# Attention on one core: TensorE takes each step's K, V or W_o group before the turn of probabilities; tail and remainder tile reordered

## The chip, the cores and the metric

One core of a Trainium2 chip runs one program. The metric is device time in microseconds, the median of several runs; a profile of one further execution shows what each engine did.

## The reference, cut to what matters

Four residual blocks on 1024 tokens of 256 channels, each behind a layer norm: a selective state-space block, a gated FFN, causal attention with 16 heads of 128, and the same FFN again.

```python
x = x + mamba(_layernorm(x))
x = x + ffn(_layernorm(x))
x = x + attention(_layernorm(x))
x = x + ffn(_layernorm(x))
# attention: weights = softmax(q @ k.T * scale + causal mask); out = (weights @ v) @ Wo + bo
# ffn: h = silu(gate) * up, 688 wide, weights looked up by index in a table of 16; out = h @ down.T
```

## The kernel before

The program is written by hand engine by engine, with semaphores between them; each engine works through its instructions in the order in which they stand. Every float32 product is made of three matmuls on pairs of a high and a low part (`product`, lines 313 to 315: high by high, low by high, high by low). So each PSUM result that feeds another product is evicted twice: ScalarE copies the high part, then VectorE subtracts it from the PSUM value and writes the low part.

Attention runs 16 heads of 8 token tiles, 128 steps n, with h, i = divmod(n, 8). In step n TensorE issues, in this order: `scores(n+2)`, `turn(n)`, the units of the step, and at even n `values(n-1)`.

- `scores(n)`: the query tile against (i+1)*128 keys, into PSUM banks 0 to 3; it waits for the exponential of step n-2.
- `turn(n)`: transposes of the normalised probabilities, up to four to a PSUM bank, banks 4 and 5 in turn. Each such half `t` waits until half t-2 is subtracted (`pT_lo`, t-1).
- units: the products that make K of the next head (`("K", h+1, s)`, at i = 0 and 2), V of the next pair of heads (at i = 1, 3, 5, 7 of a pair's second head) and W_o of the pair before (at i = 1, 3, 5, 7 of a pair's first head). The first head has only K units, the last none.
- `values(n-1)`: the turned probabilities of two steps against V. It is a job like the units: `loop_jobs` lists units and value products in the order of issue, they take banks 6 and 7 alternately, and `wait_job_bank` waits until the job two before is evicted.

ScalarE in step n: `turned_hi(n)` (one or two copies), `exp(n+2)`, the copies of the units K and V, `value_hi(n-1)`. VectorE: `row_max(n+2)`, `turned_lo(n)`, the subtraction of K and V or the addition of W_o to `res`, `inverse(n+2)`, `value_lo(n-1)`. GpSimd: `norm(n+2)` of the probabilities, pieces of the next head's queries, splits of weights.

After the last head the four W_o units of the last pair (`last_units`) and the layer norm of the second FFN follow on TensorE; VectorE makes statistics and normalised tokens (`dve_layer_norm`), GpSimd the power (`pool_layer_norm`), ScalarE and VectorE the two parts of the transposed tokens. Then `pe_ffn` runs tiles k = 0 to 11, n, m = divmod(k, 6): for each half n of the tokens six tiles m of the 688 channels, the sixth with 48 rows, each a gate and an up product of 6 matmuls of 512 columns (`gate_up`), then the down products (`down`). `load_ffn_weights` on SP's queue loads the weights of the second FFN; the low part of `wgu` waits for all 64 value products, since it lies where `pT1` lies.

Of the kernel before, what the change touches and what calls it, by code (L numbers as in the profile page):

```python
# [27 lines left out]
INTERMEDIATE = 688  # L28
EPS = 1e-5
# [23 lines left out]
def hybrid_block(  # L53
# [19 lines left out]
    assert R == P and NT == 8 and KD == 2 and CT == 4 and NB == 2 and NS == 16 and NLUT == 16  # L73
    MW = [min(P, INTER - m * P) for m in range(FM)]

    with ExitStack() as ctx:
# [61 lines left out]
        BW = INTER // 2  # L138
# [62 lines left out]
        late = (top - 4 * (KD * 2 * INTER + FM * DM) * 2 - 64) // 32 * 32  # L201
# [5 lines left out]
        wgu = fw.pair("wgu", [P, KD, 2 * INTER])  # L207
# [36 lines left out]
        wgu_dram = [nc.dram_tensor(f"wgu_dram{i}", [P, KD, 2 * INTER], F32, kind="Internal").ap() for i in range(2)]  # L244
# [85 lines left out]
        for kt in range(KD):  # L330
            for g in range(2):
                for c in range(0, INTER, BW):
                    builds.append((wgu_dram, (slice(None), kt, slice(g * INTER + c, g * INTER + c + BW)), P, BW))
# [29 lines left out]

        def step_units(n):
            h, i = divmod(n, NT)
            r, st = h // 2, (h % 2) * NT + i
            units = []
            if i in (0, 2) and h + 1 < NH:
                units.append(("K", h + 1, i // 2))
            for t in {1: (0,), 3: (1,), 5: (2,), 7: (3,)}.get(i, ()):  # L370
                if st < NT and r >= 1:
                    units.append(("O", r - 1, t))
                if st >= NT and r + 1 < NP:
                    units.append(("V", r + 1, t))
            return units
# [3 lines left out]
        last_units = [("O", NP - 1, t) for t in range(NT // 2)]  # L379
# [5 lines left out]
        all_units += last_units  # L385
        unit_no = {u: k for k, u in enumerate(all_units)}
        hi_no = {u: k for k, u in enumerate(u for u in all_units if u[0] in "KV")}
# [9 lines left out]
        loop_jobs.append(NH * NT // 2 - 1)  # L397
        job_no = {job: m for m, job in enumerate(loop_jobs)}
# [10 lines left out]
        def unit_bank(k):  # L409
# [6 lines left out]
            if k < len(first_units):  # L416
                return 4 + k % 4
            return last_units.index(u)
# [195 lines left out]
        def turn_normed(e, L, g):  # L614
# [4 lines left out]
            if g >= 2:  # L619
                e.wait_ge(ln_lo, 4 * L + g - 1)  # L620
            for t in range(2):
                for k in range(KD):
                    mm = e.transpose(psum[:, 6 + g % 2, (2 * t + k) * P:(2 * t + k + 1) * P],
                                     xn[:, 2 * g + t, k * P:(k + 1) * P], ident[:])
            mm.then_inc(ln_turned, 1)
# [233 lines left out]

        def f_slot(k):  # L860

            return 2 * ((k + 2) % 3)

        def gate_up(e, f, k, sides=(0, 1)):
            Q = 2 * FM
            n, m = divmod(k, FM)
            if sides[0] == 0:
# [13 lines left out]
        def pe_ffn(e, f):  # L881
            Q = 2 * FM

            def down(i, tiles=range(FM)):
                n = i // 4
                e.wait_ge(hid_lo, Q * f + n * FM + tiles[-1] + 1)
                if tiles[0] == 0:
# [4 lines left out]
                    if i in (6, 7):  # L892
# [5 lines left out]
                     cut(wdn, slice(0, MW[m]), m, slice(None))) for m in tiles],  # L898
# [30 lines left out]

        def pe_attention(e):  # L930
            def unit(u):
                kind, a, b = u
                k = unit_no[u]
                acc = psum[:, unit_bank(k)]
                wait_unit_bank(e, k)
                if kind in "QKV":
                    e.wait_ge(ln_lo, 8 + (2 * a + 2 if kind == "Q" else 4))
                if kind == "Q":
                    e.wait_ge(wq_split, wq_chunk(u) + 1)
                    mm = product(e, acc, [  # L940
                        (cut(wq[wq_chunk(u) % 3], slice(None), kt, slice((b % 4) * P, (b % 4 + 1) * P)),
                         cut(xnT, slice(None), kt, slice(a * HALF, (a + 1) * HALF))) for kt in range(KD)])
                elif kind == "K":
                    e.wait_ge(w_split, split_no[("wk", a // 2)])
                    mm = product(e, acc, [
                        (cut(wk, slice(None), kt, slice((a % 2) * P, (a % 2 + 1) * P)),
                         cut(xnT, slice(None), kt, slice(b * BANK, (b + 1) * BANK))) for kt in range(KD)])
                elif kind == "V":
                    e.wait_ge(w_split, split_no[("wv", a)])
                    for t in range(2):  # L950
                        mm = product(e, acc[:, t * SLAB:(t + 1) * SLAB], [
                            (cut(xnT, slice(None), kt, slice((2 * b + t) * P, (2 * b + t + 1) * P)),
                             cut(wv, slice(None), kt, slice(None))) for kt in range(KD)])
                else:
                    e.wait_ge(w_split, split_no[("wo", a)])
                    if b == 0:
                        e.wait_ge(oT_lo, 8 * (a + 1))
                    for t in range(2):
                        mm = product(e, acc[:, t * SLAB:(t + 1) * SLAB], [
                            (cut(oT[a % 2], slice(None), hh, slice((2 * b + t) * P, (2 * b + t + 1) * P)),  # L960
                             cut(wo, slice(None), hh, slice(None))) for hh in range(2)])
                mm.then_inc(unit_made, 1)
# [35 lines left out]
            def values(n):  # L998
# [7 lines left out]
                pT_pair = pT[s % 2]  # L1006
# [38 lines left out]
        def turn_views(L, g):  # L1045

            src = psum[:, 6 + g % 2].rearrange("p (t k c) -> p t k c", t=2, k=KD)
# [7 lines left out]

        def act_layer_norm(e, L):
            for g in range(NT // 2):
                turned_high(e, L, g)
# [223 lines left out]
        def act_ffn(e, f):  # L1282
            Q = 2 * FM
            for k in range(Q):
                n, m = divmod(k, FM)
# [6 lines left out]
                if k >= 1:  # L1292
                    hid_high(e, f, k - 1)
                if f == 0 and k == 0:
# [10 lines left out]
        def hid_high(e, f, k):  # L1305
            n, m = divmod(k, FM)
# [9 lines left out]

        def act_attention(e):
            def unit(u):
                kind, a, b = u
                if kind not in "KV":  # L1320
                    return
                k = unit_no[u]
                e.wait_ge(unit_made, k + 1)
                acc = psum[:, unit_bank(k)]
                if kind == "K":
                    nc.scalar.activation(unit_target(u, 0), acc, ACT.Identity,
                                         bias=bk_t[:, a:a + 1]).then_inc(unit_hi, 1)
# [733 lines left out]
```

## Time and profile before

| | us |
|---|---|
| median of 3 runs | 880.71 (880.02 to 883.88) |
| profiled execution | 880.9 |
| its span on the core | 879.1 |
| TensorE matmuls busy | 815.6 (93%) |
| TensorE weight loads busy | 706.3 (80%) |
| VectorE busy | 643.3 (73%) |
| ScalarE busy | 522.1 (59%) |
| GpSimd busy | 462.8 (53%) |

Attention's steps take the span from about 384 to 808 us, the second FFN that from about 821 to the end. Of the chain of work that ended last, 64% of the span is TensorE's, 11% VectorE's, 9% ScalarE's and 8% GpSimd's. The shares are means over the whole span; a stage has to be read by its own stretch. Matmuls are pipelined, and their ends in the records overlap the next ones' starts, so distances between starts tell more than durations.

### The profile page before, as it was taken

The page shows a single profiled execution, that of the slowest core. Times are in us where ns is not written, and L with a number is a line of the kernel's source. Part 1 is how long each engine was busy: PE and PEld are TensorE (multiplying, and loading weights), DVE is VectorE, ACT ScalarE, POOL GpSimd, SP SyncE. Part 2 cuts the span into 40 slices and gives each one's busy share as a digit, 9 for nine tenths or more (in the row PEclk, how much of TensorE's full clock was granted, in tenths as well). Part 3 has the DMA queues.
Part 4 walks back from the last instruction along what each step waited for, and adds up shares of the span by engine and source line. Part 5 has one row for each costly group of instructions (what it writes and reads, how often), then busy time and mean ns, then how long its engine had stood idle before and what let it go on. Part 6 is the DMA issues. An engine that isn't in the chain of part 4 may idle for free.

```text
span 879.1 us, 16344 instructions
## 1 busy us (share of the span) xinstructions
PE 815.6 (93%) x6056; PEld 706.3 (80%) x6056; DVE 643.3 (73%) x1115; ACT 522.1 (59%) x993; POOL 462.8 (53%) x516
## 2 busy tenths in 40 slices
PE   5999789889889999998999999999999999997898
PEld 4666678679777778877999999998999989996676
DVE  6989999999887566566766667766666766665644
ACT  6868999999864121045656566565655655554222
POOL 3521999989982513435565455555546555432100
PEclk9999899999999999999999999999999999999999
DMA  7663611211101201751101111101111001202100
GB/s 253 203 201 119 242 50 52 64 48 45 43 23 60 84 0 51 273 216 48 37 2 49 37 49 37 32 18 37 50 37 49 13 25 49 77 1 80 51 25 25
DMA packets 29742, 62.77 MB, mean 71 GB/s; under 512 B 2688, under 2 KB 15776, under 8 KB 29152
## 3 DMA queue, kind: packets, MB, share of 16 engines
q1 hardware_dynamic: 29664, 61.72, 21.2%
q8 instruction: 49, 0.80, 0.4%
q14 instruction: 29, 0.24, 0.1%
HBM read 47.92 MB, written 13.80 MB: 70 GB/s over the span
## 4 chain that ended last, share of the span: by engine, by line
PE 64%; DVE 11%; ACT 9%; POOL 8%; issue 6%; DMA 1%; SPq 0%; POOLq 0%; DVEq 0%; ACTq 0%
PE psum L313 19%; PE psum L314 18%; PE psum L315 18%; POOL weighted L1985 7%; PE psum L994 6%; ACT decay L1215 4%; ACT scaledT L1234 2%; DVE mask L1453 2%; DVE neg_max L1749 1%; PE psum L639 1%; PE psum L981 1%; DVE oT_lo L1769 1%; ACT probs L1337 1%; ACT oT_hi L1354 1%; DVE stats L1420 1%
## 5 line engine op out<-in xcount | busy, mean ns | idle before, releaser
L1882 POOL TENSOR_SCALAR probs<-probs,row_inv 128x128 f32<-128x128 f32 (+7 forms) x128 | 96.8, 756 | 182.3 <-DVE row_inv L1755 182.1
L1985 POOL TENSOR_TENSOR weighted<-states,rows 128x512 f32<-128x512 f32 x128 | 155.4, 1260 | 5.8 <-DVE states L1608 5.0
L1348 ACT ACTIVATE pT_hi<-psum 128x512 fp32r<-128x512 f32 (+1 forms) x192 | 87.3, 489 | 100.5 <-PE psum L994 100.4
L1337 ACT ACTIVATE probs<-psum,neg_max 128x128 f32<-128x128 f32 (+7 forms) x128 | 95.1, 743 | 24.0 <-DVE neg_max L1749 19.8
L1763 DVE TENSOR_TENSOR pT_lo<-psum,pT_hi 128x512 fp32r<-128x512 f32 (+1 forms) x192 | 100.5, 551 | 11.3 <-ACT pT_hi L1348 10.1
L1749 DVE TENSOR_REDUCE neg_max<-psum 128x1 f32<-128x128 f32 (+7 forms) x128 | 95.5, 747 | 7.7 <-PE psum L981 7.3
L732 PE MATMUL psum<-ident,scaledT 128*128 128x128 f32 x496 | 80.2, 286 | 17.1 <-DVE states L1608 10.8
L1215 ACT ACTIVATE decay<-dt,aneg 128x512 f32<-128x512 f32 x124 | 88.8, 716 | 5.3 <-DVE states L1608 5.3
L994 PE MATMUL psum<-ident,probs 128*128 128x128 f32 x576 | 85.5, 275 | 6.7 <-DVE pT_lo L1763 5.8
L313 PE MATMUL psum<-pT_hi,v_hi 128*128 128x256 f32 x320 | 89.8, 281 | 1.6 <-DVE pT_lo L1763 1.6
L315 PE MATMUL psum<-pT_hi,v_lo 128*128 128x256 f32 x320 | 90.0, 281 | 0.0
L314 PE MATMUL psum<-pT_lo,v_hi 128*128 128x256 f32 x320 | 90.0, 281 | 0.0
L1234 ACT ACTIVATE scaledT<-dtuT,bct 128x512 f32<-128x512 f32 x120 | 85.6, 715 | 0.0
L737 PE MATMUL psum<-ident,weighted 128*128 128x128 f32 x512 | 78.8, 278 | 6.6 <-POOL weighted L1985 4.4
L732 PEld LDWEIGHTS psum<-ident,scaledT 128*128 128x128 f32 x496 | 55.7, 144 | 35.2 <-DVE states L1608 23.2
L1608 DVE TENSOR_TENSOR_SCAN states<-decay,states,psum 128x512 f32<-128x512 f32 x64 | 77.4, 1263 | 3.1 <-POOL weighted L1985 2.3
L1608 DVE TENSOR_TENSOR_SCAN states<-decay,psum 128x512 f32<-128x512 f32 x60 | 70.6, 1208 | 2.1 <-POOL weighted L1985 1.2
L313 PE MATMUL psum<-kT_hi,q_hi 128*128 128x128 f32 (+2 forms) x192 | 68.9, 359 | 1.3 <-ACT probs L1337 1.3
L737 PEld LDWEIGHTS psum<-ident,weighted 128*128 128x128 f32 x512 | 60.8, 144 | 9.4 <-POOL weighted L1985 6.9
L994 PEld LDWEIGHTS psum<-ident,probs 128*128 128x128 f32 x576 | 62.0, 141 | 7.8 <-issue 4.8
L315 PE MATMUL psum<-kT_hi,q_lo 128*128 128x128 f32 (+2 forms) x192 | 65.6, 341 | 0.0
L314 PE MATMUL psum<-kT_lo,q_hi 128*128 128x128 f32 (+2 forms) x192 | 65.5, 341 | 0.0
(199 smaller groups left out, 2244.7 us busy)
## 6 DMA issues: line engine op xcount, KB each, us to landing
rows<-bc_dram SPq DMA_DIRECT2D x33, 256.0 KB, 3.2
xn<-q_dram SPq DMA_DIRECT2D x16, 512.0 KB, 4.2
idx<-in_indices SPq DMA_DIRECT2D x8, 688.0 KB, 5.6
wq_raw<-in_Wq SPq DMA_DIRECT2D x8, 512.0 KB, 4.0
q_dram<-qstage SPq DMA_DIRECT2D x1, 4096.0 KB, 13.3
q_dram<-qstage SPq DMA_DIRECT2D x1, 3072.0 KB, 12.6
wgu_hi<-wgu_dram SPq DMA_DIRECT2D x2, 1376.0 KB, 6.5
wgu_lo<-wgu_dram SPq DMA_DIRECT2D x2, 1376.0 KB, 8.5
```

The costliest lines, as they stand in the source:

```text
L313: e.matmul(acc, wh, mh, start=first and i == 0, stop=False)
L314: e.matmul(acc, wh, ml, start=False, stop=False)
L315: mm = e.matmul(acc, wl, mh, start=False, stop=last and i == n - 1)
L732: mm = e.transpose(drive[j % 2][:, k * P:(k + 1) * P], scaledT[s % 3][:, k, c * P:(c + 1) * P], ident[:])
L737: mm = e.matmul(psum[:, k, c * P:(c + 1) * P], src[:, k * P:(k + 1) * P], ident[:], start=first, stop=last, is_transpose=True)
L994: mm = e.transpose(psum[:, 4 + t % 2, (j - a) * P:(j - a + 1) * P], probs[n % 2][:, j * P:(j + 1) * P], ident[:])
L1215: nc.scalar.activation(decay_at(j), dt[:, c, half * HALF:(half + 1) * HALF], ACT.Exp, scale=aneg[:, c, s % NS:s % NS + 1]).then_inc(decay_ ...
L1234: nc.scalar.activation(scaledT[s % 3][:, k], src, ACT.Copy, scale=bct[:, half * HB + k, n:n + 1]).then_inc(scaled, 1)
L1337: nc.scalar.activation(dst, src, ACT.Exp, bias=neg_max[:, h, i:i + 1], accum_out=row_sum[:, h, i:i + 1]).then_inc(exp_done, 1)
L1608: nc.vector.tensor_tensor_scan(state(j), decay_at(j), drive[j % 2] if s else first_drive[:, c], 0.0 if s < NS else last_state(j - CT * NS) ...
L1749: nc.vector.tensor_reduce(neg_max[:, h, i:i + 1], src, mybir.AxisListType.XY if len(src.shape) == 3 else AX_X, ALU.max, negate=True).then_ ...
L1985: nc.gpsimd.tensor_tensor(weighted[c], state(j), rows[s % 3][:], ALU.mult).then_inc(weighed, 1)
```

## The change

1. In `pe_attention` the units of a step are issued before `turn(n)` and no longer after it. The orders of ScalarE and VectorE in a step stay.
2. The last pair's W_o units and the transposes of normalised tokens (`N`, units of their own now) are placed in steps 4 to 7 of the last head (`late_units`) and between tiles of the second FFN (`last_units`); statistics, normalisation and power on VectorE and GpSimd follow them. A W_o unit of the last pair waits only for its own value tile.
3. In the last head's odd value tiles the turned probabilities go to `v2[0]` instead of `pT1`, and the second load of `wgu` waits for 60 value products instead of 64.
4. The remainder rows of gate (48) and up (48) stand in one weight tile of 112 rows, with 16 columns of zero indices between: one product of 6 matmuls in place of two. In the second half of the tokens this tile comes first instead of last (`f_tile`).

```diff
+GATE_UP = 1392
+        late_units = {4: [("O", NP - 1, 0)], 5: [("O", NP - 1, 1)], 6: [("N", 0)], 7: [("O", NP - 1, 2), ("N", 1)]}
+        last_units = {0: ("N", 2), 1: ("O", NP - 1, 3), 4: ("N", 3)}
+
+        def turned_home(s):
+            return v2[0] if s % 2 and s >= NH * NT // 2 - 4 else pT[s % 2]
...
+            if h == NH - 1:
+                units += late_units.get(i, [])
...
                 if f == 1 and i == 1:
-                    e.wait_ge(pv_made, NH * NT // 2)
+                    e.wait_ge(pv_made, NH * NT // 2 - 4)
...
+        def f_tile(k):
+            n, m = divmod(k, FM)
+            return n, (m - n) % FM
+
+        def up_made(k, m):
+            if m == FM - 1:
+                return psum[UP_AT:UP_AT + FREM, f_slot(k)]
+            return psum[:, f_slot(k) + 1]
...
-                if m == 0:
+                if k % FM == 0 and f == 0:
                     e.wait_ge(ln_lo, 4 * (2 * f + 1) + 2 * n + 2)
+                if k % FM == 0 and f == 1:
+                    e.wait_ge(unit_done, unit_no[("N", 2 * n + 1)] + 1)
             for g in sides:
-                mm = product(e, psum[0:MW[m], f_slot(k) + g], [
-                    (cut(wgu, slice(None), kt, slice(g * INTER + m * P, g * INTER + m * P + MW[m])),
+                at, rows = (g * FULL + m * P, P) if m < FM - 1 else (2 * FULL, UP_AT + FREM)
+                if g and m == FM - 1:
+                    continue
+                mm = product(e, psum[0:rows, f_slot(k) + g], [
+                    (cut(wgu, slice(None), kt, slice(at, at + rows)),
...
                     gate_up(e, f, k)
+                if f == 1 and k in last_units:
+                    pe_unit(e, last_units[k])
...
+            if u[0] == "N":
+                e.wait_ge(ln_xn, NT * 3 + 2 * u[1] + 2)
+                turn_tokens(e, acc, u[1]).then_inc(unit_made, 1)
+                return
...
+                if a == NP - 1:
+                    e.wait_ge(oT_lo, 8 * a + 4 + b + 1)
+                elif b == 0:
+                    e.wait_ge(oT_lo, 8 * (a + 1))
...
                 if n + 2 < NH * NT:
                     scores(n + 2)
-                turn(n)
                 for u in units_at[n]:
                     unit(u)
+                turn(n)
                 if n % 2 == 0 and n:
                     values(n - 1)
             values(NH * NT - 1)
-            for t, u in enumerate(last_units):
-                unit(u)
-                if t >= 2:
-                    turn_normed(e, 3, t - 2)
-            turn_normed(e, 3, 2)
-            turn_normed(e, 3, 3)
...
+                if f == 1 and k in last_units:
+                    dve_unit(e, last_units[k])
+                if f == 1 and k == 1:
+                    last_statistics(e, 3)
+                if f == 1 and k == 2:
+                    ln_normalise(e, 3, 3)
...
                 turned_lo(n)
+                if n == (NH - 1) * NT + 5:
+                    ln_normalise(e, 3, 0)
                 for u in units_at[n]:
                     unit(u)
...
+                p = n - (NH - 1) * NT
+                if p in (4, 5, 7):
+                    last_statistics(e, (4, 5, 7).index(p))
+                if p == 6:
+                    ln_normalise(e, 3, 1)
             value_lo(NH * NT - 1)
-            dve_layer_norm(e, 3, lambda i: (unit_done, unit_no[("O", NP - 1, i // 2)] + 1),
-                           lambda i: None if i % 2 else unit(("O", NP - 1, i // 2)))
+            ln_normalise(e, 3, 2)
...
-                if st in (12, 13):
+                if r + 1 < NP and st in (12, 13):
                     split("wo", r, st - 12)
+                if r + 1 == NP and st in (8, 9):
+                    split("wo", r, st - 8)
+                p = n - (NH - 1) * NT
+                if p in (4, 5, 7):
+                    pool_rstd(e, 3, (4, 5, 7).index(p))
+            pool_rstd(e, 3, 3)
```

## Rows read from the trace of the kernel before

**Rows 1.** Busy us (count) of PE, PEld, DVE, ACT, POOL by stretch; clock, DMA.
```profile
403.90:407.20 3.30, 3.30 (x17) 3.30 (x16) 1.70 (x5) 1.31 (x4) 2.83 (x3) 0.50 0.03 5
411.00:786.00 375.00, 374.02 (x2819) 343.79 (x2818) 253.39 (x536) 221.32 (x506) 204.41 (x265) 1.00 0.11 36
797.00:808.40 11.40, 7.09 (x59) 6.61 (x57) 5.50 (x10) 5.09 (x10) 3.27 (x4) 1.00 0.03 6
```
**Rows 2.** Groups by line, 411 to 786 us: count, busy us, mean ns, idle before.
```profile
L313 PE MATMUL psum<-wo_hi,oT_hi 128*128 128x256 f32 x112 | 33.8, 302 | 1.0
```
**Rows 3.** Timeline (start us, us, engine, line), steps 7 and 0, after a V group.
```profile
647.15 1.04 PE L994 MATMUL psum<-ident,probs 128*128 128x128 f32 x8
647.95 0.37 PE L313 MATMUL psum<-wv_hi,xnT_hi 128*128 128x256 f32 x1
...
649.46 0.34 PE L313 MATMUL psum<-kT_hi,q_hi 128*128 128x384 f32 x1
...
651.56 0.28 PE L313 MATMUL psum<-pT_hi,v_hi 128*128 128x256 f32 x1
...
648.83 0.48 ACT L1337 ACTIVATE probs<-psum,neg_max 128x256 f32<-128x256 f32 x1
...
649.66 0.60 ACT L1329 ACTIVATE v_hi<-psum 128x512 fp32r<-128x512 f32 x1 [0.26 <-PE psum L315]
...
648.49 1.29 DVE L1763 TENSOR_TENSOR pT_lo<-psum,pT_hi 128x512 fp32r<-128x512 f32 x2 [0.28 <-ACT pT_hi L1348]
650.29 0.69 DVE L1743 TENSOR_TENSOR v_lo<-psum,v_hi 128x512 fp32r<-128x512 f32 x1 [0.52 <-ACT v_hi L1329]
```
**Rows 4.** Timeline, steps 2 and 3 of the same head.
```profile
631.24 0.50 PE L994 MATMUL psum<-ident,probs 128*128 128x128 f32 x3
631.49 0.48 PE L313 MATMUL psum<-xnT_hi,wk_hi 128*128 128x512 f32 x1
...
632.96 0.28 PE L313 MATMUL psum<-pT_hi,v_hi 128*128 128x256 f32 x1
...
634.79 0.61 PE L994 MATMUL psum<-ident,probs 128*128 128x128 f32 x4
...
631.83 0.49 ACT L1348 ACTIVATE pT_hi<-psum 128x384 fp32r<-128x384 f32 x1 [0.75 <-PE psum L994]
632.63 0.80 ACT L1337 ACTIVATE probs<-psum,neg_max 128x640 f32<-128x640 f32 x1 [0.31 <-DVE neg_max L1749]
...
633.42 0.68 ACT L1326 ACTIVATE kT_hi<-psum,small_t 128x512 fp32r<-128x512 f32 x1
...
634.13 0.75 DVE L1740 SCALAR_TENSOR_TENSOR kT_lo<-psum,small_t,kT_hi 128x512 fp32r<-128x512 f32 x1 [1.07 <-ACT kT_hi L1326]
```
**Rows 5.** Timeline, steps 5 and 6; the last row is of the first head.
```profile
641.38 0.82 PE L994 MATMUL psum<-ident,probs 128*128 128x128 f32 x6
...
643.84 0.39 PE L994 MATMUL psum<-ident,probs 128*128 128x128 f32 x2
...
642.09 0.87 ACT L1348 ACTIVATE pT_hi<-psum 128x512 fp32r<-128x512 f32 x2 [1.09 <-PE psum L994]
...
403.15 1.10 PE L994 MATMUL psum<-ident,probs 128*128 128x128 f32 x7 [2.28 <-DVE pT_lo L1763]
```
**Rows 6.** Timeline, end of attention and start of the second FFN.
```profile
807.87 0.48 DVE L1769 SCALAR_TENSOR_TENSOR oT_lo<-psum,small_t,oT_hi 128x256 fp32r<-128x256 f32 x1 [3.63 <-ACT oT_hi L1354]
...
808.50 0.36 PE L313 MATMUL psum<-wo_hi,oT_hi 128*128 128x256 f32 x1 [1.18 <-DVE oT_lo L1769]
...
821.30 0.78 PE L313 MATMUL psum<-xnT_hi,wgu_hi 128*128 128x512 f32 x1
```
**Rows 7.** Timeline, remainder tile and the next; first FFN's down product.
```profile
839.40 0.59 ACT L1290 ACTIVATE f_tanh<-psum 48x512 f32<-48x512 f32 x1 [1.68 <-PE psum L315]
...
842.18 0.60 ACT L1290 ACTIVATE f_tanh<-psum 128x512 f32<-128x512 f32 x1 [1.67 <-PE psum L315]
...
295.32 0.36 PE L313 MATMUL psum<-wdn_hi,hid_hi 128*128 128x256 f32 x1 [0.88 <-DVE hid_lo L1715]
```

More of the change, by code:

```diff
@@ L206, in hybrid_block @@
         fw = cursor(late)
-        wgu = fw.pair("wgu", [P, KD, 2 * INTER])
+        wgu = fw.pair("wgu", [P, KD, GATE_UP])
         wdn = fw.pair("wdn", [P, FM, DM])
@@ L384, in hybrid_block @@
             all_units += units_at[n]
-        all_units += last_units
+        all_units += last_units.values()
         unit_no = {u: k for k, u in enumerate(all_units)}
-        hi_no = {u: k for k, u in enumerate(u for u in all_units if u[0] in "KV")}
+        hi_no = {u: k for k, u in enumerate(u for u in all_units if u[0] in "KVN")}
         wq_chunk = lambda u: u[1] * 4 + u[2] // 4
@@ L397, in hybrid_block @@
         loop_jobs.append(NH * NT // 2 - 1)
+        loop_jobs += last_units.values()
         job_no = {job: m for m, job in enumerate(loop_jobs)}
@@ L415, in unit_bank @@
                 return k % 6
-            if k < len(first_units):
-                return 4 + k % 4
-            return last_units.index(u)
+            return 4 + k % 4
         def wait_unit_bank(e, k):
@@ L897, in down @@
                     (cut(hid[n], slice(0, MW[m]), m, slice((i % 4) * P, (i % 4 + 1) * P)),
-                     cut(wdn, slice(0, MW[m]), m, slice(None))) for m in tiles],
+                     cut(wdn, slice(0, MW[m]), m, slice(None)))
+                    for m in (f_tile(n * FM + t)[1] for t in tiles)],
                     first=tiles[0] == 0, last=tiles[-1] == FM - 1)
@@ new lines, in dve_unit @@
+        def dve_unit(e, u):
+            k = unit_no[u]
+            acc = psum[:, unit_bank(k)]
+            if u[0] == "N":
+                e.wait_ge(unit_hi, hi_no[u] + 1)
+                src, dst = normed_views(acc, u[1])
+                nc.vector.tensor_tensor(dst[1], src, f32(dst[0]), ALU.subtract).then_inc(unit_done, 1)
+                return
+            kind, a, b = u
+            if kind == "Q":
+                e.wait_ge(unit_made, k + 1)
+                nc.vector.tensor_scalar(qstage[a][:, :, b], acc.rearrange("p (h t) -> p h t", t=HTOK), bq_t[:, b:b + 1], SCALE,
+                                        ALU.add, ALU.mult).then_inc(unit_done, 1)
+            elif kind == "O":
+                e.wait_ge(unit_made, k + 1)
+                if a == 0:
+                    e.wait_ge(bo_added, NT)
+                else:
+                    e.wait_ge(unit_done, unit_no[("O", a - 1, b)] + 1)
+                both = res[:, 2 * b:2 * b + 2].rearrange("p t c -> p (t c)")
+                nc.vector.tensor_tensor(both, both, acc, ALU.add).then_inc(unit_done, 1)
+            else:
+                e.wait_ge(unit_hi, hi_no[u] + 1)
+                hi = f32(unit_target(u, 0))
+                if kind == "K":
+                    nc.vector.scalar_tensor_tensor(out=unit_target(u, 1), in0=acc, scalar=bk_t[:, a:a + 1],
+                                                   in1=hi, op0=ALU.add, op1=ALU.subtract).then_inc(unit_done, 1)
+                else:
+                    nc.vector.tensor_tensor(unit_target(u, 1), acc, hi, ALU.subtract).then_inc(unit_done, 1)
@@ L2022, in index_tiles @@
 def index_tiles(f):
-    half = INTERMEDIATE // 2
+    half = GATE_UP // 4
     gate, up, down = (np.asarray(f[n + "_idx"]).T for n in ("gate", "up", "down"))
+    full = INTERMEDIATE // P * P
+    between = np.zeros((gate.shape[0], P // 2 - INTERMEDIATE % P), gate.dtype)
+    both = np.concatenate([gate[:, :full], up[:, :full], gate[:, full:], between, up[:, full:]], axis=1)
     parts = []
-    for k in range(0, gate.shape[0], P):
-        for t in (gate, up):
-            parts += [t[k:k + P, c:c + half] for c in range(0, INTERMEDIATE, half)]
+    for k in range(0, both.shape[0], P):
+        parts += [both[k:k + P, c:c + half] for c in range(0, GATE_UP, half)]
     parts += [down[m:m + P] for m in range(0, INTERMEDIATE, P)]
```

177 lines of the change are left out of this document (76 added, 101 removed).

## The prediction

> **What bounds the kernel now.** I read the page first (engine shares, then the chain that ended last), then busy time by stretch, then the timeline engine by engine in one pair of heads. The chain lies mostly on TensorE. The stretch from the second head to the start of the last, 375.00 us, has matmul records in 374.02 us of it at a granted clock of 1.00, against 253.39 us on VectorE, 221.32 on ScalarE and 204.41 on GpSimd [rows 1]. TensorE takes its instructions in the order of the program, and there that order never stalls: the only idle of any size is before W_o products, 1.0 us over the stretch [rows 2]. So in the fourteen heads from the second to the fifteenth no order of the same work can win more than about 1 us. TensorE does stand still at the ends: in the last head, which has no K, V or W_o group, it is busy for 7.09 of 11.40 us [rows 1], W_o begins after 1.18 us of waiting, and the second FFN begins at 821.30, 12.8 us after W_o began [rows 6].
>
> **Step order.** A step n (token tile i of 8, head h) now runs scores(n+2), turn(n), group, values(n-1 at even n). After the change the group stands ahead of turn(n). ScalarE and VectorE keep theirs: copy of the turned probabilities, exponential n+2, then the group's copy; VectorE row maximum, subtraction of the turned, then the group's, then reciprocal. So everything those two engines do in a step that follows turn(n) starts later by a group, 1.51 us (649.46 - 647.95) [rows 3], and the group's own eviction is queued behind it. TensorE gains nothing in return where it had no gap. What matters is who waits for these evictions: behind a new wait of TensorE stand all its later matmuls, and the other engines, which have slack, wait for those. A finished subtraction reaches TensorE after 0.15 us (807.87 + 0.48 to 808.50) [rows 6].
>
> **a. Step 3, group on K's bank.** Groups and value products alternate between two PSUM banks, so the group of step 3 (V or W_o) takes the bank of step 2's K. New distance on TensorE from turn(2) to that group: 634.79 - 631.24 = 3.55, less the K group 632.96 - 631.49 = 1.47, which now lies ahead: 2.08 us. Chain from turn(2): 0.59 to the copy, copy 0.49, exponential 0.80, K's copy 0.68 plus 0.03, K's subtraction 0.75, hand-over 0.15: 3.49 us [rows 4]. TensorE waits 1.41 us. Today K's subtraction ends at 634.88, and turn(3), begun at 634.79, is all the cover there is. Heads 1 to 14: 14 x 1.41 = 19.7 us (1.2 to 1.6 each).
>
> **b. Step 6, turn on turn.** Turns share two PSUM banks too: turn(6)'s first half needs the first half of turn(5) evicted. Step 6 has no group, and step 5's now lies ahead of turn(5), so only scores of 128 columns stand between: 643.84 - 641.38 = 2.46, less 1.51: 0.95 us. The chain: 0.71 to the copy (642.09), copy 0.60 and subtraction 0.69 (a 512-column pair) [rows 3], 0.03 and 0.15 for hand-overs: 2.18 us. Wait 1.23 us. The first head, which has no group in step 5, shows this wait today: 2.28 us idle at 403.15, until the subtraction [rows 5]; it is longer there because the row maximum also came late. 14 x 1.23 = 17.2 us (1.0 to 1.5 each).
>
> **c. Step 0, values on the bank of step 7's group.** From turn(7) to the value product: 651.56 - 647.15 = 4.41, less 1.51: 2.90 us. After a V group: exponential ends at 649.31, 2.16 after the turn began, V's copy 0.60, 0.03, subtraction 0.69, 0.15: 3.63, wait 0.73. After a W_o group: both subtractions of turn(7) end at 649.78, 2.63 after, addition 0.69 (bounded by V's subtraction of the same size), 0.15: 3.47, less some overlap: wait 0.5. Into heads 2, 4 .. 14: 7 x 0.73 = 5.1; into 3 .. 13: 6 x 0.5 = 3.0; into the last head, where the K group of 1.47 that covers is missing: 1.9. Sum 10.0 us (6 to 13) [rows 3].
>
> **d. Small ones.** The V of step 1 must be evicted before values in step 2; no row shows that chain alone. By the chain of a it is near a tie, 0 to 0.4 each, 0.2 taken: 7 heads, 1.5 us. The first W_o group of a pair already waits for the last value tile (1.0 us in seven places) [rows 2]; turn(1), two transposes of 0.10 (eight take 0.80) [rows 3], now comes behind that wait instead of in it: 7 x 0.2 = 1.4 us.
>
> Sum of the loop: 19.7 + 17.2 + 10.0 + 1.5 + 1.4 = 49.8 us.
>
> **e. Tail.** Three of the four last W_o groups and two transposes of the normalised tokens go into steps 4 to 7, the rest into the second FFN's first tiles. Today TensorE idles 4.3 us of 797 to 808.4, and of the 12.8 us up to 821.30 only some 8 are work (four groups of 1.51, four short turns of about 0.5): 4.8 idle, and about 1 us because the next matmuls start at half clock (0.78 for the first) [rows 6]. What is late next: the first transposes wait for statistics and normalisation behind turn(5)'s subtractions (about 2.6 us after turn(5)), the third W_o group waits like today's first (1.2), and the last values wait for turn(7)'s eviction and the addition in front of theirs (about 2.6). So 6.4 idle for 10.1: -3.7 us (-8 to 0). The wgu loads start earlier, by the wait on SP's queue lowered by four value tiles, and nothing waits for them. POOL's four short pow pairs and the earlier W_o split move to places where POOL is idle: nothing.
>
> **f. Remainder tile.** The 48-row tile takes as long as a full one (next tile 2.78 us later) [rows 7], in two halves; merged it takes one: 1.39 us less, four times, 5.6 us. In the first FFN the down product waits for VectorE (0.88 us at 295.32) [rows 7], which gets no less work; in the second the remainder of the second half now comes right behind the last transposes, whose eviction it needs. Each saves between 0 and 2.8: -1.6 and -1.1 taken. First head: K ahead of turn(2) covers a short wait there, -1 (-1.5 to +1). Mask building, 348 for 344 columns: +0.3.
>
> **Sum.** 49.8 - 3.7 - 2.7 - 1.0 + 0.3 = +42.7 on the profiled execution's 880.9 (879.1 span and 1.8 around it; median of the runs 880.71): **923.6 us**. With all waits at their low ends (38) and gains at their high (13): 906; the other way round (58 and 3): 936.
>
> **Rivals.**
> (1) Faster, 873: the waits cost nothing, and only the 7 us of the ends show. That holds if TensorE has slack inside the heads; it decides below 0.5 us of new waits a head (7 / 14). Against it: 374.02 of 375.00 busy, and twelve matmuls of a group in 1.51 us [rows 3], one right behind the other. Chance 0.06.
> (2) Partly absorbed, 892: weight loads are busy for only 343.79 of the 375.00 us [rows 1]; if that is TensorE's real load, 31.2 of the 49.8 are swallowed: 880.9 + 18.6 - 7.1 = 892. Against it: matmuls start one behind the other whatever the loads do. The Trainium skill ("Perfetto Trace Analysis", Identifying the Most-Contended Engine) holds matmul busy time a poor measure of headroom and the share of weight loads a good one; by that rule this rival would win. The trace bears it out little, as 375 us with almost no gap leave no room to catch up. Chance 0.04.
> (3) The clock falls as well, 947: after the 2.28 us idle of the first head the granted clock is 0.50, 1.2 GHz, from 403.9 to 407.2, which costs 1.65 us; once a head that is 14 x 1.65 = 23. Against it: in 797 to 808.4, with 4.3 us idle in pieces, it stays at 1.00 [rows 1], and no new piece but the last head's is above 1.5. Chance 0.08. The Trainium skill ("TensorE: Matmul & The Clock Gate", What's actually happening) says the lower clock is the default and recent activity lifts it; by that rule this rival gains on mine, and the row of 797 to 808.4 speaks against it here.
> (4) The change does only half of this: b is covered because the first half of turn(5) is evicted sooner than 2.18 us, or a by a faster copy: 906. Chance 0.07.
> Mine: 0.75.
>
> **Chances.** A measurement tells about 0.5% of this kernel from no change. Faster 0.06 (rival 1), same 0.02 (between 1 and 2), slower 0.92. Range 904 to 942: mine with its bounds and rival 4, and it stops short of 3.
>
> **What the profile after would show.** In each head from 1 to 14, TensorE idle before the first matmul of step 3's group, released by K's subtraction, 1.4 us; idle before turn(6), released by the turned subtraction, 1.2 us; idle before values of step 0, 0.5 to 0.7; a pair of heads at 60 us instead of 53.3. The second FFN's first gate product some 4 us earlier relative to the last head; the remainder tile with 6 products for 12. Wrong would be: no idle at these places (then rival 1), the idle there but the clock at 0.50 too (rival 3), or K's copy on ScalarE ahead of the exponential.

## The result and the profile after

The changed kernel takes 922.18 us in the median of four runs (917.96 to 924.45), the kernel before, run beside it, 881.97 (880.02 to 883.88). The ratio is 1.0454, with a 95% interval of 1.0427 to 1.048. The profiled execution took 921.09 us with a span of 919.3, which is 40.2 more than the span before.

The engines' busy time by the page of the kernel after: TensorE's matmuls are busy 7.2 us longer than before (815.6 there), ScalarE 7.2 shorter, the others within 1.3. So some 33 of the 40 us lie where TensorE has no matmul.

```profile
PE 822.8 (90%) x6032; PEld 711.4 (77%) x6032; DVE 643.7 (70%) x1115; ACT 514.9 (56%) x993; POOL 461.5 (50%) x516
```

Three distances between marks add up to the whole change. A mark is the start of a TensorE instruction that both kernels have: the mask product that closes the scores of step 120, the first of the last head, and the first gate product of the second FFN. The predicted column comes from the steps of the prediction, sorted by place. The first row is 49.8 less turn(6) of the fifteenth head (1.2) and the values into the last head (1.9), both of which fall after the mark, then -1.0, +0.3 and -1.6.

| stretch | predicted | measured |
|---|---|---|
| start to the mark at step 120 | +44.4 | +43.83 |
| from there to the first gate product of the second FFN | -0.6 | -3.87 |
| second FFN | -1.1 | +0.23 |
| sum | +42.7 | +40.19 |

Busy time by stretch (us; PE, PEld, DVE, ACT, POOL with counts; granted clock; DMA share and GB/s), kernel after, from the second head to the start of the last, and from there to the second FFN:

```profile
432.00:821.00 389.00, 357.27 (x2601) 322.35 (x2600) 233.01 (x494) 197.84 (x469) 189.58 (x245) 1.00 0.10 34
821.00:861.20 40.20, 32.39 (x253) 29.88 (x252) 26.23 (x63) 18.69 (x43) 11.60 (x17) 1.00 0.19 72
```

The kernel before does the same matmuls (2604) in 347 us:

```profile
432.00:779.00 347.00, 346.02 (x2604) 317.77 (x2603) 235.24 (x497) 204.64 (x469) 190.84 (x246) 1.00 0.12 38
```

TensorE has no gap before and 31.7 us of gaps after, at the same clock of 1.00. The loop's 42 us are more than its recorded idle, since matmul ends are modelled and overlap the next start; distances between starts tell the price, as the front of this document says. The waits of TensorE over the whole span after (what is waited for: us in total, times, longest):

```profile
PE psum L1030 <- DVE pT_lo L1804: 16.7, 17, 1.1
PE psum L316 <- DVE kT_lo L1778: 13.5, 14, 1.0
...
PE psum L316 <- DVE oT_lo L1810: 3.6, 8, 1.2
...
PE psum L316 <- DVE res L1773: 3.3, 7, 2.3
...
PE psum L316 <- DVE v_lo L1781: 2.9, 7, 0.4
PE psum L316 <- DVE xnT_lo L1474: 2.7, 1, 2.7
PE psum L634 <- DVE xn L1465: 2.3, 1, 2.3
```

The first row is the turned probabilities (the prediction's b), the second K's subtraction (a, 14 times), `res` and `v_lo` the bank of step 7's group (c). `oT_lo` is W_o's wait, the only one of these in the loop before, with 1.0 us there [rows 2]; its 1.2 lies in the last head, as do 2.3 of `res` and the wait for `xn`. The 2.7 of `xnT_lo` lie in the first FFN.

One wait of each kind, from the timeline of the kernel after (start, duration, engine, line). Steps 2 and 3 of an odd head, which answer to [rows 4]:

```profile
598.97 0.49 PE L1030 MATMUL psum<-ident,probs 128*128 128x128 f32 x3
...
599.55 0.49 ACT L1386 ACTIVATE pT_hi<-psum 128x384 fp32r<-128x384 f32 x1 [1.18 <-PE psum L1030]
...
599.94 0.79 ACT L1375 ACTIVATE probs<-psum,neg_max 128x640 f32<-128x640 f32 x1
...
600.71 0.69 ACT L1361 ACTIVATE kT_hi<-psum,small_t 128x512 fp32r<-128x512 f32 x1
...
601.43 0.75 DVE L1778 SCALAR_TENSOR_TENSOR kT_lo<-psum,small_t,kT_hi 128x512 fp32r<-128x512 f32 x1 [0.80 <-ACT kT_hi L1361]
...
602.24 0.39 PE L316 MATMUL psum<-wv_hi,xnT_hi 128*128 128x256 f32 x1 [0.96 <-DVE kT_lo L1778]
```

ScalarE copies K only after the turned probabilities and the exponential, 1.74 us after turn(2) began, though K's matmuls stood ahead of that turn. The V group on the same bank starts 0.06 us after K's subtraction ends. Steps 5 and 6, as in [rows 5]:

```profile
611.09 0.87 ACT L1386 ACTIVATE pT_hi<-psum 128x512 fp32r<-128x512 f32 x2 [1.37 <-PE psum L1030]
...
611.72 1.02 DVE L1804 TENSOR_TENSOR pT_lo<-psum,pT_hi 128x512 fp32r<-128x512 f32 x2 [0.35 <-ACT pT_hi L1386]
...
612.56 0.41 PE L1030 MATMUL psum<-ident,probs 128*128 128x128 f32 x2 [0.99 <-DVE pT_lo L1804]
```

And the end of attention, as in [rows 6]: transposes of normalised tokens, the third W_o group, the last values, the second FFN's first product.

```profile
848.45 0.63 PE L634 MATMUL psum<-ident,xn 128*128 128x128 f32 x4 [2.32 <-DVE xn L1465]
...
853.09 0.35 PE L316 MATMUL psum<-wo_hi,oT_hi 128*128 128x256 f32 x1 [1.18 <-DVE oT_lo L1810]
...
858.38 0.36 PE L316 MATMUL psum<-v_hi 128*128 128x256 f32 x1 [2.32 <-DVE res L1773]
...
861.26 0.44 PE L316 MATMUL psum<-xnT_hi,wgu_hi 128*128 128x512 f32 x1
```

The waits of 2.3 and 1.2 us are those which the prediction put there. The first gate product now runs at full clock (0.44 us for the 0.78 of [rows 6]).

### The profile page after: what moved, and what is told of

The parts are those of the page before. It is cut to its first block, busy times and chain, and to the rows that moved or that the text cites. A ratio compares the mean times of both kernels' runs of the same rounds, so it can differ in the third digit from the quotient of the medians.

```text
span 919.3 us, 16300 instructions
## 1 busy us (share of the span) xinstructions
PE 822.8 (90%) x6032; PEld 711.4 (77%) x6032; DVE 643.7 (70%) x1115; ACT 514.9 (56%) x993; POOL 461.5 (50%) x516
## 4 chain that ended last, share of the span: by engine, by line
PE 53%; DVE 10%; ACT 8%; POOL 5%; issue 4%; ACTq 0%; DVEq 0%; POOLq 0%
PE psum L316 17%; PE psum L317 14%; PE psum L318 14%; PE psum L1030 6%; POOL weighted L2038 4%; ACT probs L1375 3%; ACT pT_hi L1386 2%; DVE pT_lo L1804 2%; DVE kT_lo L1778 1%; DVE states L1636 1%; DVE v_lo L1781 1%; ACT kT_hi L1361 1%; PE psum L743 1%; DVE neg_max L1790 1%; ACT v_hi L1364 1%
## 5 line engine op out<-in xcount | busy, mean ns | idle before, releaser
L1386 ACT ACTIVATE pT_hi<-psum 128x512 fp32r<-128x512 f32 (+2 forms) x186 | 84.4, 491 | 167.8 <-PE psum L1030 167.8
L1804 DVE TENSOR_TENSOR pT_lo<-psum,pT_hi 128x512 fp32r<-128x512 f32 (+2 forms) x186 | 97.0, 549 | 94.8 <-ACT pT_hi L1386 94.6
L316 PE MATMUL psum<-pT_hi,v_hi 128*128 128x256 f32 (+1 forms) x308 | 88.1, 286 | 4.1 <-DVE v_lo L1781 2.9
L317 PE MATMUL psum<-pT_lo,v_hi 128*128 128x256 f32 (+1 forms) x308 | 86.5, 281 | 0.0
L318 PE MATMUL psum<-pT_hi,v_lo 128*128 128x256 f32 (+1 forms) x308 | 86.3, 280 | 0.0
L1030 PEld LDWEIGHTS psum<-ident,probs 128*128 128x128 f32 x576 | 65.3, 141 | 22.1 <-issue 17.4
L316 PE MATMUL psum<-kT_hi,q_hi 128*128 128x128 f32 (+2 forms) x192 | 73.9, 385 | 1.9 <-ACT probs L1375 1.9
```

The source lines that it names most:

```text
L316: e.matmul(acc, wh, mh, start=first and i == 0, stop=False)
L317: e.matmul(acc, wh, ml, start=False, stop=False)
L318: mm = e.matmul(acc, wl, mh, start=False, stop=last and i == n - 1)
L1030: mm = e.transpose(psum[:, 4 + t % 2, (j - a) * P:(j - a + 1) * P], probs[n % 2][:, j * P:(j + 1) * P], ident[:])
L1386: nc.scalar.activation(dst[0], src, ACT.Copy).then_inc(pT_hi, 1)
L1804: nc.vector.tensor_tensor(dst[1], src, f32(dst[0]), ALU.subtract).then_inc(pT_lo, 1)
```

## The experiments

The theory: the order on TensorE alone costs all of the loss, by three separate waits a head (a, b, c); the rest of the change gains. The rivals: the loss comes from the tail's other edits or from the clock; or the order is harmless in itself and it is the mismatch with ScalarE's and VectorE's order that costs; or the waits stand for one another, so that removing one part leaves the sum as it was. "A pair" below is the distance between the same step's starts two heads on: 53.33 us before, 59.81 after. "Tail" is the second row of the table above: 44.03 before, 40.16 after.

**The order undone.** The changed kernel with `turn(n)` ahead of the units again, in all heads.

```diff
+                turn(n)
                 for u in units_at[n]:
                     unit(u)
-                turn(n)
```

> The changed kernel with one part undone: turn(n) again ahead of the step's group, on TensorE, in all heads; tail and remainder tile stay as changed. Theory (the new waits of TensorE in heads 1 to 14 come from the order alone): the 46 us that the heads grew by go away, a pair of heads takes 53.3 us again, and the time is 874 to 878 us, a little under the kernel before, since the gain of the tail stays. Rival (the moved tail or the merged remainder tile costs part of the 40 us): above 885 us. Rival (the clock): the pair shrinks by less than the waits' sum of 6.1 us.

Measured: 871.80 us, ratio to the kernel before 0.989 (0.9853 to 0.9927). A pair is 53.33 again and the stretch of the loop has no gap (busy time by stretch):

```profile
434.00:781.00 347.00, 346.01 (x2604) 317.78 (x2603) 235.31 (x497) 204.41 (x469) 190.23 (x246) 1.00 0.12 38
```

So the whole loss hangs on those two lines, and what is left of the change is a gain of 1.1%. It came out below the range expected, because the tail fell as well: 33.40 us, 6.8 less than after and 10.6 less than before. The order had cost something in the last head too. (The profiled execution holds a stretch at half clock in the first FFN besides, told at the end.)

**The order alone.** The kernel before with the same two lines swapped and nothing else.

```diff
-                turn(n)
                 for u in units_at[n]:
                     unit(u)
+                turn(n)
```

> The kernel before with only the order on TensorE changed: each step's group ahead of turn(n); no tail, no remainder change. Theory: the whole loss is there and none of the gains: 925 to 931 us, and waits of 1.2 us at the group of step 3, 1.2 us at turn(6), 0.4 to 0.7 us at the values of step 0, fourteen times each. Rival (the waits need the new tail, or the last head's units): under 910 us.

Measured: 926.15 us, ratio 1.0512 (1.0477 to 1.0547); a pair is 59.81, as after, and the tail 46.67, 2.6 more than before. The waits of its loop (430 to 790 us) are those of the kernel after:

```profile
PE psum L994 <- DVE pT_lo L1763: 11.9, 12, 1.0
PE psum L313 <- DVE kT_lo L1740: 11.5, 12, 1.0
PE psum L313 <- DVE v_lo L1743: 2.5, 6, 0.4
PE psum L313 <- DVE oT_lo L1769: 2.1, 6, 0.4
PE psum L313 <- DVE res L1735: 1.0, 6, 0.2
```

Together the two runs show that the order causes the loss in the loop with and without the rest. In the loop they leave nothing over: a pair takes 53.33 in both kernels with the old order and 59.81 in both with the new. At the tail it costs 2.6 us in the kernel before and 6.8 in the changed one, whose last head has groups to be put ahead.

**ScalarE and VectorE in the new order too.** If the mismatch of orders is the cause, evicting the groups ahead of the turned probabilities (in all heads but the last) should remove a and c and leave b.

```diff
@@ act_attention, and the same in dve_attention around turned_lo(n)
+                first = n // NT < NH - 1
+                for u in units_at[n] if first else []:
+                    unit(u)
                 turned_hi(n)
...
-                for u in units_at[n]:
+                for u in units_at[n] if not first else []:
                     unit(u)
```

> The changed kernel with the orders of ScalarE and VectorE turned as well, in all heads but the last: the group's copy and subtraction or addition ahead of the turned probabilities of the same step. Theory (the group's eviction stands behind turn(n), copy and exponential): the waits at step 3's group (1.2 us) and at the values of step 0 (0.4 to 0.7 us) vanish, 16.7 + 9 us, while the wait at turn(6) stays at 1.2 to 1.4 us, as it hangs on turn(5)'s own eviction: 893 to 901 us. Rival (any order with the group ahead costs TensorE the same, whoever evicts first): 918 to 925 us. Rival (all waits are of one kind, the eviction order): 878 to 884 us.

Measured: 895.84 us, ratio 1.0168 (1.0139 to 1.0198); a pair is 56.53. Waits in the loop:

```profile
PE psum L1030 <- DVE pT_lo L1807: 12.5, 12, 1.1
PE psum L316 <- DVE oT_lo L1813: 2.5, 7, 0.4
```

The rows of K, V and `res` are gone, b and the first W_o group's wait stay. So a and c came from the mismatch. b did not: it is the missing cover between turn(5) and turn(6), whatever the other engines do first.

**Parts of the order.** In the changed kernel, units stand ahead of `turn(n)` only where a condition holds.

```diff
+                ahead = <condition>
+                if not ahead:
+                    turn(n)
                 for u in units_at[n]:
                     unit(u)
-                turn(n)
+                if ahead:
+                    turn(n)
```

First and last head only, `n // NT in (0, NH - 1)`, a candidate for a better version:

> The changed kernel with the group ahead of turn(n) in the first and the last head alone, turn first in heads 1 to 14. Theory: in the first head K ahead of turn(2) covers a short wait (0.8 us), in the last head the moved W_o groups and transposes ahead of the turn gain or lose up to 2 us: 0 to 3 us under e1, 872 to 877 us. Rival (the order loses in the last head too, as the transposes of the normalised tokens hold up turn(6)): 1 to 4 us above e1.

Measured: 877.03 us, ratio 0.9955 (0.9937 to 0.9972). It is 5 us worse than the order undone everywhere: its tail is 39.08 us against 33.40, and from the first score product of attention to the mask product of step 16 it takes 47.89 against 46.93, though the forecast had a gain in the first head. Waits of TensorE in that tail (778 to 817 us):

```profile
PE psum L634 <- DVE xn L1469: 2.3, 1, 2.3
PE psum L316 <- DVE res L1777: 2.3, 1, 2.3
PE psum L316 <- DVE oT_lo L1814: 1.2, 1, 1.2
```

The same stretch with the order undone everywhere (779 to 813 us):

```profile
PE psum L316 <- DVE res L1773: 0.4, 1, 0.4
PE psum L1030 <- DVE v_lo L1804: 0.3, 1, 0.3
PE psum L316 <- DVE oT_lo L1810: 0.3, 1, 0.3
PE psum L1030 <- DVE pT_lo L1804: 0.2, 1, 0.2
```

The three new waits of the last head are therefore of the order as well, and not of the moved W_o and transposes.

Steps 2 and 3, `n % NT in (2, 3)`, to measure a:

> The changed kernel with the group ahead of turn(n) in steps 2 and 3 of each head alone, turn first in all others. Theory (step a: the group of step 3 waits for K of step 2, whose eviction stands behind turn(2), copy and exponential): TensorE idle 1.2 us before the group of step 3 in heads 1 to 14, no new idle elsewhere; a pair grows from 53.3 to 55.7 us, 14 x 1.2 = 17 us over e1 (871.8): 887 to 891 us. Rival (the waits of a head are one chain, and the later ones come of the earlier): idle before turn(6) too, and over 900 us.

Measured, one run: 892.15 us (before beside it 881.77); a pair is 56.60. Waits in the loop:

```profile
PE psum L316 <- DVE kT_lo L1782: 11.7, 12, 1.0
PE psum L1030 <- DVE pT_lo L1808: 3.5, 7, 0.5
```

Step 3 alone, `n % NT == 3`, where K's group is still behind turn(2):

> The changed kernel with the group ahead of turn(n) in step 3 of each head alone. Theory: K of step 2 is evicted as early as in e1, and the group of step 3 comes only a turn of three or four transposes sooner (0.37 us), where it had about 0.1 us of cover: idle 0 to 0.3 us in 14 places, 0 to 4 us over e1: 872 to 876 us. Rival (it is the place of step 3's own group that makes the wait of 1.2 us, not the K group's): 17 us over e1, 887 to 891 us.

Measured, one run: 878.42 us; a pair is 54.35. K's row is gone, the row of the turned probabilities stays:

```profile
PE psum L1030 <- DVE pT_lo L1808: 3.5, 7, 0.5
```

The difference of the two, 2.25 us a pair or 1.12 a head, is what a costs. That step 3 alone makes TensorE wait 0.5 us at turn(6) of the seven heads with V groups was in neither theory's reckoning; step 3's V is evicted later there and the delay seems to be handed on to step 5, but which instruction carries it was not tried. In the kernel after it falls into b's wait: step 6 takes 1.25 us more there after a V and after a W_o group alike.

Step 5 alone, `n % NT == 5`, to measure b:

> The changed kernel with the group ahead of turn(n) in step 5 of each head alone. Theory (step b: turn(6) comes right behind turn(5) and waits for its eviction): idle 1.2 us before turn(6) in heads 1 to 14, nothing else, a pair at 55.8 us, 17 us over e1: 887 to 891 us; a little more if the last head loses too. Rival (b needs the delays of the steps before): under 880 us.

Measured, one run: 891.48 us, of which 4.3 belong to half clock in the first FFN. A pair is 55.76, that is +2.43, or 1.21 a head:

```profile
PE psum L1030 <- DVE pT_lo L1808: 12.9, 13, 1.0
```

Steps 7 and 0, `n % NT in (7, 0)`, to measure c:

> The changed kernel with the group ahead of turn(n) in steps 7 and 0 of each head alone. Theory (step c: the values of step 0 take the bank of step 7's group, evicted behind turn(7)): idle 0.44 us after a W_o and 0.68 after a V group, a pair at 54.4 us, 8 to 10 us over e1 with the last head's 1.5: 879 to 883 us. Rival (the K group of step 0 ahead matters as well, and delays step 1's group): above 885 us.

Measured, one run: 880.35 us; a pair is 54.62, +1.29. The values start 0.68 us after the last transpose before them where step 7's group was a V group, and 0.44 after it where it was W_o:

```profile
PE psum L316 <- DVE v_lo L1785: 2.9, 7, 0.4
PE psum L316 <- DVE res L1777: 1.0, 6, 0.2
```

Added up for one pair, a, b and c are 2.25 + 2.43 + 1.29 = 5.97 of the 6.48 us. With the whole of steps 2 and 3 (3.27) the sum would be 6.99, since the wait at turn(6) that step 3 brings alone and b's are the same wait and not paid twice. Distances from one step's first score product to the next, averaged over the pairs from step 16 to 111, settle it place by place (growth in us, each against the order undone):

| step | kernel after | the part alone |
|---|---|---|
| 3 (a), in both heads | 1.12, 1.11 | 1.13, 1.12 (steps 2 and 3) |
| 6 (b), in both heads | 1.25, 1.25 | 1.25, 1.25 (step 5) |
| 0 (c), after V, after W_o | 0.78, 0.55 | 0.79, 0.55 (steps 7 and 0) |
| all others together | 0.43 | |

So a, b and c have the same size alone and together, and the rival by which they stand for one another falls, but for the wait of step 3 at turn(6). The 0.43 lie in step 1 with the first W_o group (0.14), in the two steps 2 (0.27) and the two steps 4 (0.16), less 0.14 elsewhere; what makes them there was not tried.

**What the merged remainder tile gains.** With the order undone, the remainder's product is issued a second time into the other bank, so that only the merging's saving on TensorE is taken back.

```diff
-                if g and m == FM - 1:
-                    continue
```

> e1 with the merged remainder product issued twice, the second time into the other bank of its slot, where nobody reads it: TensorE's work in the four remainder tiles is again that of the kernel before, 4 x 1.39 us. Theory after the traces (in the first FFN the down product waits for VectorE either way, in the second 1.3 us were saved): 1 to 2 us over e1, 872 to 875 us. Rival (step f as predicted): 2.7 us over e1. Rival (TensorE bounds both FFNs): 5.6 us over e1, 876 to 879 us.

Measured: 872.25 us, ratio 0.9886 (0.9867 to 0.9905); the 0.45 us over the order undone are less than the spread of either's runs, so the traces have to tell. The second FFN takes 59.41 us for 58.04, so the merging saves 1.37 there. The first FFN up to its first down product takes 36.51 us here and in the kernel after. What became of the saving is seen in the waits of 250 to 340 us; the kernel with the product issued twice:

```profile
PE psum L316 <- DVE hid_lo L1747: 2.1, 2, 1.2
PE psum L316 <- DVE xnT_lo L1472: 1.3, 1, 1.3
```

and the kernel after:

```profile
PE psum L316 <- DVE xnT_lo L1474: 2.7, 1, 2.7
PE psum L316 <- DVE hid_lo L1749: 1.9, 2, 1.2
```

TensorE reaches the second half of the tokens 1.4 us sooner and waits 1.4 us longer for their turned tokens (`xnT_lo`), which VectorE makes at its own pace. That is the first half's saving. The second half's merged tile comes right behind this wait, and what it saves goes to the clock. Busy time by stretch from there: the kernel after, the product issued twice, and the run with steps 7 and 0, whose first FFN is the same program as the kernel after's.

```profile
290.00:293.40 3.40, 3.40 (x9) 2.50 (x9) 1.72 (x3) 0.62 (x2) 3.32 (x2) 0.52 0.70 227
```

```profile
290.70:294.00 3.30, 3.29 (x15) 2.55 (x15) 1.74 (x3) 0.27 (x1) 3.22 (x2) 1.00 0.67 224
```

```profile
289.12:292.52 3.40, 3.40 (x15) 2.72 (x16) 2.83 (x5) 1.12 (x2) 3.32 (x2) 1.00 0.68 224
```

After the 2.7 us of waiting the kernel after runs at a granted clock of 0.52, nine matmuls where the others take fifteen. In the nine profiles with the merged tile issued once, the wait is 2.65 to 2.92 us and the clock of the 3.4 us behind it 0.50 to 0.63 in eight; with steps 7 and 0 alone it stayed at 1.00, and there the stretch up to the first down product takes 34.68 us, 1.83 less than 36.51. In the three profiles with two products (wait 1.3 us) it stayed at 1.00.

**A version that beats both.** With the order undone, the one wait left in the loop was the first W_o group of a pair, in step 1 [rows 2]. Here the first W_o group of a pair goes from step 1 to step 3 and the second from 3 to 4.

```diff
+            if st < NT and r >= 1:
+                units += [("O", r - 1, t) for t in {3: (0,), 4: (1,), 5: (2,), 7: (3,)}.get(i, ())]
             for t in {1: (0,), 3: (1,), 5: (2,), 7: (3,)}.get(i, ()):
-                if st < NT and r >= 1:
-                    units.append(("O", r - 1, t))
```

> e1 (turn first in all heads, tail and remainder as changed) with one more edit: the first W_o group of a pair goes from step 1 to step 3, the second from 3 to 4, a step that has none. Theory (TensorE is the bound inside the heads, and its only idle there is the 0.41 us at a pair's first W_o group, which waits for the last value tile): that wait is gone, a pair takes 52.9 us for 53.3, 7 x 0.41 = 2.9 us under e1: 867 to 870 us. Rival (without a group in step 1 a turn or a product of steps 1 and 2 waits instead): 871 to 876 us.

Measured: 867.25 us, ratio 0.9825 (0.9805 to 0.9846), the fastest of all. A pair is 52.95, so the move is worth 2.7 us in seven pairs (0.38 each). The medians differ by 4.55 from the order undone, but that run's profile has the half clock in the first FFN told at the end, and this one's has not; more than 2.7 is not shown to come of the move. The loop is TensorE without a gap:

```profile
433.00:777.00 344.00, 344.00 (x2600) 317.20 (x2600) 231.98 (x495) 204.54 (x468) 190.25 (x246) 1.00 0.12 38
```

## Why the prediction came out as it did

The time and the mechanism of the loop came out as forecast: TensorE's loop was full, an order of the same work could win nothing there, and the waits a, b and c stand at the places named. But f brought nothing in the first FFN, a was mis-sized, c into the last head was put at the wrong place, and the first head's term had the wrong sign. That the sum came within 2.5 us is in part luck, as the errors have both signs: of the 43.83 us in the first row, 1.07 lie ahead of the first score product (forecast -1.3), 0.39 from there to the mask product of step 16 (forecast +0.6) and 42.37 in the loop (forecast 45.1). The 1.07 cannot be told from the variation between executions: in the profiles of the nine kernels that issue the merged tile once, one program up to attention, the first gate product of the first FFN starts anywhere from 258.81 to 261.12 us, and here 1.34 later than before.

- **a** was mis-sized: 1.12 us a head and not 1.41, so 15.7 in fourteen heads for 19.7. The row above shows where: K's subtraction hands over in 0.06 us, where the prediction took 0.15 from W_o, and the records of ScalarE overlap a little (the exponential starts 0.39 us into a copy of 0.49). From turn(2) to the group it is 3.27 us, not 3.49. Step 3 alone, with K's group still behind turn(2), has no such wait: so it is the moved K group that uses up the distance, as the prediction reckoned.
- **b** held: 1.25 by step for 1.23. **c** held in the pairs, 0.78 and 0.55 us by step for 0.73 and 0.5. Into the last head 1.0 was idle for the 1.9 forecast, and by another mechanism. As no K group stands in step 120, the job two before its value product is the value product of step 118, and not step 7's W_o group; what is seen is 0.81 before turn(120), released by the turned subtraction of step 119 (a wait of b's kind), and 0.21 before the values, for their own turned probabilities.
- **d and the first W_o group**: the V of step 1 brings no wait that a row shows. The two terms gave 0.4 a pair together; 0.43 is there, but only 0.14 of it in the step of the first W_o group, so the sum is right by luck.
- **The loop** over thirteen heads, from the mask product of step 16 to that of step 120, grew by 42.37 us; by the prediction's terms the same thirteen give 45.1 (13 x 2.64, 8.1 and 2.7). a's error is more than the difference (13 x 0.29 = 3.8); b, c and the others came out about 1 above theirs.
- **e** gained somewhat more than forecast. Tail and second FFN have to be read together, as some 2.9 us of matmuls (a W_o group and two sets of transposes) moved from the one into the other: -3.6 measured for -1.7. The waits of the last head came as written, 2.3, 1.2 and 2.3 us recorded, 5.8 for the 6.4 predicted; with b and c they make 7.8 us of idle in the tail for 9.5, and 8.8 were there before for the 9.1 of the prediction. What the prediction did not see is where those waits come from: it charged them to the moved tail. With the order undone the tail is 33.40, so the moved work is worth 10.6 us there, and the order takes 6.8 of it back.
- **f** brought nothing in the first FFN: -1.6 was taken between 0 and -2.8, and it was 0, the low end. The step that failed is that the prediction put the clock there at nothing. The half of the saving ahead of the second half's `xnT_lo`, a wait which the prediction did not name, became waiting; the other half went to the granted clock of 0.52 behind that longer wait. Where the clock stayed at 1.00 the saving was 1.83, near the 1.6. The down product's `hid_lo` hardly changed (1.9 us for 2.1). In the second FFN the merging saved 1.37 for 1.1 predicted; that it still grew by 0.23 is the work moved into it.
- **The first head**: from its first score product to the mask product of step 16 it went from 48.43 to 48.82, with one wait of a in it. That looks like -0.7 for the -1.0 forecast, but both profiles have half clock there, at different steps (before [rows 1]; after, 0.70 from 401.04 to 403.94). Of the runs with 1.00 throughout, the order undone takes 46.93 and the first and last head ahead 47.89: in the first head the order costs 1.0, the forecast's worst bound, and gains nothing.

The rivals. The first (waits cost nothing, 873) falls by the loop's 31.7 us of idle. The second (partly absorbed, 892) falls too: a, b and c came through in the pair in the size that each has alone. By the Trainium skill ("Perfetto Trace Analysis", Identifying the Most-Contended Engine) the weight loads' share should have told the headroom; here they covered 317.77 of 347.00 us before, and the 29 us that this leaves took up nothing: 31.7 us of recorded idle came out as 42 us of time. The matmul row, full to 346.02 us, was the one that told it in this case. The third (the clock falls, 947) falls by the granted clock of 1.00 in both stretches after; pieces of up to 2.3 us of idle in the last head left it there. The clock did fall in this kernel, but in the first FFN and the first head. The fourth (only half, 906) falls by the rows of a and b, which both stand.

## What to carry to other kernels

On an engine that takes its work in order and has no gap, an order of the same work can only be judged by the chain each eviction makes: count for every buffer the distance from the instruction that fills it to the one that takes it next, and move nothing that is part of that distance. When an order is changed on the producer, look at the queues of the engines that evict: with their order changed along with it, half of the loop's loss was gone (3.28 of 6.48 us a pair; the ratio fell from 1.0454 to 1.0168). A change that loses as a whole may hold parts that gain: here the tail and the remainder, without the order, made the kernel 1.1% faster, and with the first two W_o groups moved later, where a wait in the profile had pointed, it is 1.75% faster. And work taken from the engine that bounds the kernel can come back as a longer wait and a lower clock behind it, as the merged tile's did in the first FFN: read the granted clock behind every wait that a change makes longer.

## What was not expected of the chip

With the order undone, the profiled execution shows TensorE at half clock in the first FFN, after a wait of 1.16 us (timeline row, then busy time by stretch):

```profile
318.20 0.38 PE L316 MATMUL psum<-wdn_hi,hid_hi 48*128 48x256 f32 x1 [1.16 <-DVE hid_lo L1749]
```

```profile
318.00:324.00 6.00, 5.80 (x28) 4.86 (x28) 3.84 (x7) 1.81 (x4) 0.00 (x0) 0.68 0.00 0
324.00:330.00 6.00, 6.00 (x26) 5.55 (x26) 0.00 (x0) 0.00 (x0) 0.00 (x0) 0.50 0.00 0
```

The granted clock fell to 0.50, that is to 1.2 GHz, for some 10 us while the matmuls stood one behind the other, and the stretch from the first down product to the end of the first FFN took 4.3 us more (37.85 for 33.5). The same was seen in the profile with step 5's group ahead. The kernel after has the same idle in that place and kept 1.00:

```profile
315.00:330.00 15.00, 13.84 (x93) 12.04 (x92) 9.91 (x20) 3.98 (x7) 0.49 (x1) 1.00 0.00 0
```

The waits of 2.3 us in its last head left the clock at 1.00 as well, while behind the waits of 2.65 to 2.92 us for `xnT_lo` in the first FFN it fell in eight profiles of nine. So the same program at the same place can go either way, and the length of the single wait does not decide; what does is open, and was not tried.
